# Splitting the head weights and loading the first tile's unit vectors inside the last step of the mixing stage

## The chip, the cores and the metric

The kernel runs on one core of one Trainium2 chip. The metric is device time in microseconds (us). The engines are TensorE (PE; PEld is its weight load), VectorE (DVE), ScalarE (ACT), GpSimd (POOL) and SyncE (SP, which here only issues DMAs). A "q" behind an engine's name means a DMA or another instruction issued by its sequencer. All tensors in question are float32 (`fp32r` is float32 in the form that TensorE reads).

## The reference, cut to what matters

```python
attn_r = out_r @ Wo_r.T + bo_r;  attn_i = out_i @ Wo_i.T + bo_i
R = einsum('bnd,ned->bne', attn_r, int_Wr) - einsum('bnd,ned->bne', attn_i, int_Wi)
I = einsum('bnd,ned->bne', attn_r, int_Wi) + einsum('bnd,ned->bne', attn_i, int_Wr)
...
f = cos(phase_i - phase_j) * strength            # for each pair of the N = 4 parts
sup_r = einsum('bijd,bjd->bd', f, R)             # and sup_i with I, both divided by their norm
mr = sup_r @ meas_Mr.T - sup_i @ meas_Mi.T;  mi = sup_r @ meas_Mi.T + sup_i @ meas_Mr.T
z = gelu(layernorm(sqrt(mr ** 2 + mi ** 2) @ post_W.T + post_b))
h = relu(concat([z, r_x]) @ W_top1 + b_top1);  h = relu(h @ W_top2 + b_top2);  y = h @ W_top3
```

Here B = 1024, D = 512. The cosine of a phase difference is taken from unit vectors: the mixing stage divides (R, I) by its magnitude, and the last stage multiplies and adds the unit vectors of two parts.

## The kernel before, in words

Four stages follow each other, with a barrier of all engines between them: encoder, attention, mixing, and the last one (top). Products are made from three matmuls: each operand is split into a high part (`hi`, a copy by ACT rounded to `fp32r`) and a low part (`lo`, the rest, by a subtraction of DVE or POOL, line 45), and hi*hi, hi*lo, lo*hi are summed.

**Mixing** (`mixing_stage`) has 8 steps (4 parts n times 2 halves of the batch). A step multiplies by `w_o` (the "wo" phase: PE into `wo_ps`, ACT and DVE split the result), and then goes through 4 turns t of 128 rows each. A turn is called tile i = 4 * step + t, so there are tiles 0 to 31. For each tile, PE makes three products into five banks `k_ps` and runs ahead of the rest as far as banks are free. All engines work through an order written out by hand. ACT does in turn t: `root(i-1)` (a mask and a square root, L1189 and L1190), `store_unit(i-2)` (L1200), `k1_to_sbuf(i)` (a bank to SBUF, L1170), `store(i)` (L1176), `squares(i)` (L1182). DVE does `reciprocal(i-1)` (L1269), then `combine(i)` (L1262 and L1264, R and I of tile i; one input is in PSUM). POOL does `squares_sum(i)` (L1091), `unit_vector(i)` (L1096 and L1098), and a gather of the embedding tables (L1101, an indirect DMA). In all steps but the last, ACT and DVE also split the next step's input in each turn. The last step has no next input.

**Top** (`top_stage`) goes through 8 tiles of the batch in a pipeline of four lanes. In its step 0, DVE makes six cosines (`cosine`, L1680 `pair` and L1682 `factor`) and six zero masks (`masks`, L1690) from the unit vectors `unit` and `zero`; POOL adds mask and cosine (L1525); ACT makes diagonal matrices from `strength` and the identity (L1563, L1564); PE sums weights from both into `wt_ps` (`add_weights`, L1848); ACT copies them out (`weight`, L1574), and POOL multiplies them by the states `r` (`weighted`, L1533). In step 1, DVE makes the next tile's cosines and sums the weighted states (`sum_two`, L1700). Also in step 0, the head weights (16 pieces of 128 x 512 of `w_head`, 2 of `w_top2`) come in through the buffers `sup` and `msq`, four at a time; ACT copies the high parts (L1556) and DVE subtracts the low parts, 9 of them after the third cosine and 9 after the sixth. SP issues, in this order: first tile's `zero` and `unit`, identity, four pieces, `r` of tile 0, `zero` and `unit` of tile 1, the other 14 pieces (each waits for a low part that frees its buffer), `r` of tile 1, `rows`, `tx`.

Of the kernel before, what the change touches and what calls it, by code (L numbers as in the profile page):

```python
# [939 lines left out]
def mixing_stage(nc, o_dram, w_o, b_o, w_int, r_dram, u_dram, z_dram, ids, tables, idx, strength):  # L940
# [5 lines left out]
    TILES = STEPS * T  # L946
    O_SLOTS = 4
    WO_BANKS, K_BANKS = 3, 5
# [7 lines left out]
    with ExitStack() as ctx:  # L956
# [6 lines left out]
        wo_hi, wo_lo = sb("wo_hi", [P, 2, DT, D], F32R), sb("wo_lo", [P, 2, DT, D], F32R)  # L963
        wi_hi, wi_lo = sb("wi_hi", [P, 3, DT, D], F32R), sb("wi_lo", [P, 3, DT, D], F32R)
        w_raw = sb("mix_w_raw", [P, PARTS, D], F32)
        w_sum = sb("mix_w_sum", [P, 2, D], F32)
        bo = sb("bo", [P, 2, DT], F32)
        o_raw = sb("o_raw", [P, O_SLOTS, COLS], F32)
        ot_hi, ot_lo = sb("ot_hi", [P, 2, DT, COLS], F32R), sb("ot_lo", [P, 2, DT, COLS], F32R)
# [24 lines left out]
        u_stored, z_stored = [sem("u_stored_0"), sem("u_stored_1")], sem("z_stored")  # L994

# [10 lines left out]
        def _(sp):  # L1006
# [30 lines left out]
            for step in range(1, STEPS):  # L1037
                for part in range(PARTS):
                    load_o(step, part)
                if step % HALF == 1 and step // HALF + 1 < N:  # L1040
                    for dt in range(DT):
                        load_wi(step // HALF + 1, dt)
            for slot in range(2):
# [84 lines left out]
        def _(act):  # L1128
# [72 lines left out]

            act.wait_ge(consts_in, 18)
# [3 lines left out]
            for step in range(STEPS):  # L1206
# [7 lines left out]
                for t in range(T):  # L1214
# [8 lines left out]
                    if i >= 2:  # L1223
                        store_unit(i - 2)
                    k1_to_sbuf(i)
# [8 lines left out]
        def _(dve):  # L1234
# [35 lines left out]

            dve.wait_ge(consts_in, 18)
            for part in range(PARTS):
                low_of_out(0, part)
            for step in range(STEPS):
# [7 lines left out]
                for t in range(T):  # L1282
# [77 lines left out]
def top_stage(nc, r_dram, u_dram, z_dram, t_dram, strength, w_head, w_top2, head_rows, ident_dram, y_dram):  # L1360
# [12 lines left out]
    WP = 4 * DT  # L1373
# [7 lines left out]
    with ExitStack() as ctx:  # L1381
# [5 lines left out]

        w_hi, w_lo = sb("wh_hi", [P, WP, D], F32R), sb("wh_lo", [P, WP, D], F32R)
        w2_hi, w2_lo = sb("w2_hi", [P, DT, D2], F32R), sb("w2_lo", [P, DT, D2], F32R)
# [6 lines left out]
        zero = sb("zero", [P, 2, N, D], BF16)  # L1396
        zeros = sb("zeros", [P, 2, D], BF16)
        unit = sb("unit", [P, 2, N, 2, D], F32)
# [23 lines left out]
        w_in = [sem(f"top_w_in_{stage}") for stage in range(4)]  # L1422
        w_hi_made, w_lo_made = sem("top_w_hi_made"), sem("top_w_lo_made")
# [15 lines left out]

        PIECES = WP + 2  # L1440
        STAGES = 4

        def w_piece(part, i):
            if i < WP:
# [558 lines left out]
```

## Time and profile before

| | us |
|---|---|
| median of 3 runs | 3179.37 (3179.36 to 3183.23) |
| the profiled execution | 3177.84 |
| its span | 3176.0 |
| mixing, last step: end of the wo phase on PE | about 2755.8 |
| mixing, last step: PE's last product ends | about 2789 |
| mixing: last unit vector made by POOL | 2806.4 |
| top: first instruction | 2812.8 |
| top: DVE's first cosine | 2822.7 |
| top: POOL's first weighted state | 2862.7 |
| top: DVE's first sum (`sum_two`) | 2875.6 |

Times with two decimals are starts in the profiled execution, from the start of its span. PE is busy for 94% of the span as a whole, but between 2789 and 2900 it stands nearly still: this is where the change acts. Mixing is called the time to 2812.8, top the rest (363 us).

### The profile page before, as it was taken

To read this page: it belongs to the slowest core of one execution; us is meant where nothing else is said; L and a number is where in the kernel's file an instruction comes from. 1 tells how busy PE (TensorE), PEld (TensorE's weight loads), DVE (VectorE), ACT (ScalarE), POOL (GpSimd) and SP (SyncE) were. 2 spreads that over 40 slices of the span, in tenths; PEclk is the share of its full clock that TensorE was granted. 3 is DMA by queue.
4 is the path that set the end of the run, shared out by engine and by line. 5 is a ranking of instruction groups with operands and counts; after the bars stand their busy time and mean duration, and the time that the engine had idled before them with its cause. 6 is when DMAs were issued, how large, how long until landed. Compare 5 with 4: busy or idle time off the path is not lost. (4 is left out here: it accounts for less than half of the span.)

```text
span 3176.0 us, 44884 instructions
## 1 busy us (share of the span) xinstructions
PE 2984.9 (94%) x14416; PEld 2458.0 (77%) x14416; DVE 1487.0 (47%) x1694; ACT 1468.1 (46%) x2293; POOL 1388.3 (44%) x1042
## 2 busy tenths in 40 slices
PE   8999999999999999999899999999889999936997
PEld 6888888888888888887688888888767877814666
DVE  1104433102102434200666666666567777659993
ACT  3223645423223554522656656656555445423443
POOL 4444444444444444444332343322255455336651
PEclk9999999999999999999999999999989999967998
DMA  4333333533333233333422232222152442254330
GB/s 153 96 110 95 96 110 118 175 120 113 98 100 106 95 101 119 123 119 112 134 67 66 66 93 66 68 64 64 37 176 95 156 149 93 103 192 167 127 129 7
DMA packets 236334, 339.82 MB, mean 107 GB/s; under 512 B 20432, under 2 KB 127312, under 8 KB 233040
## 3 DMA queue, kind: packets, MB, share of 16 engines
q1 hardware_dynamic: 210448, 281.76, 28.5%
q10 hardware_dynamic: 24768, 56.73, 4.6%
q8 instruction: 60, 0.98, 0.1%
q0 software_dynamic: 1024, 0.07, 0.1%
q14 instruction: 34, 0.28, 0.0%
HBM read 265.08 MB, written 73.40 MB: 107 GB/s over the span
## 5 line engine op out<-in xcount | busy, mean ns | idle before, releaser
L45 POOL TENSOR_TENSOR w_lo<-w_raw,w_hi 128x512 fp32r<-128x512 f32 x548 | 714.2, 1306 | 792.3 <-ACT w_hi L181 792.0
L181 ACT CAST w_hi<-w_raw 128x512 fp32r<-128x512 f32 x548 | 339.5, 623 | 847.7 <-PE enc_mm L40 831.8
L38 PE MATMUL enc_mm<-x_hi,w_hi 128*128 128x512 f32 x1664 | 650.3, 391 | 12.6 <-DVE x_lo L45 12.2
L40 PE MATMUL enc_mm<-x_hi,w_lo 128*128 128x512 f32 x1664 | 648.2, 390 | 0.0
L39 PE MATMUL enc_mm<-x_lo,w_hi 128*128 128x512 f32 x1664 | 648.2, 390 | 0.0
L45 POOL TENSOR_TENSOR s_lo<-s_raw,s_hi 128x512 fp32r<-128x512 f32 x128 | 161.7, 1294 | 487.4 <-ACT s_hi L533 487.4
L38 PEld LDWEIGHTS enc_mm<-x_hi,w_hi 128*128 128x128 f32 x1664 | 312.9, 188 | 79.6 <-DVE x_lo L45 12.2
L39 PEld LDWEIGHTS enc_mm<-x_lo,w_hi 128*128 128x128 f32 x1664 | 312.8, 188 | 65.4 <-issue 1.0
L40 PEld LDWEIGHTS enc_mm<-x_hi,w_lo 128*128 128x128 f32 x1664 | 312.8, 188 | 65.1
L38 PE MATMUL proj_ps<-s_hi,wq_hi 128*128 128x512 f32 x512 | 207.9, 406 | 13.0 <-POOL s_lo L45 12.0
L40 PE MATMUL proj_ps<-s_hi,wq_lo 128*128 128x512 f32 x512 | 201.3, 393 | 0.0
L38 PE MATMUL enc_mm<-h_hi,w_hi 128*128 128x512 f32 x512 | 200.9, 392 | 0.0
L39 PE MATMUL proj_ps<-s_lo,wq_hi 128*128 128x512 f32 x512 | 200.6, 392 | 0.0
L40 PE MATMUL enc_mm<-h_hi,w_lo 128*128 128x512 f32 x512 | 199.3, 389 | 0.0
L39 PE MATMUL enc_mm<-h_lo,w_hi 128*128 128x512 f32 x512 | 199.2, 389 | 0.0
L299 DVE TENSOR_TENSOR acc<-acc,norm 128x512 f32<-128x512 f32 x64 | 86.6, 1354 | 209.8 <-ACT norm L187 209.8
L315 DVE TENSOR_TENSOR acc<-acc,pre_r 128x512 f32<-128x512 f32 x32 | 31.8, 994 | 304.9 <-ACT pre_r L203 304.9
L1848 PE MATMUL wt_ps<-factor,diag 128*128 128x512 f32 x192 | 100.4, 661 | 78.6 <-POOL factor L1525 78.6
L38 PE MATMUL k_ps<-wi_hi,at_hi 128*128 128x512 f32 x384 | 153.5, 400 | 7.2 <-issue 5.4
L40 PE MATMUL k_ps<-wi_hi,at_lo 128*128 128x512 f32 x384 | 153.2, 399 | 0.0
L39 PE MATMUL k_ps<-wi_lo,at_hi 128*128 128x512 f32 x384 | 153.1, 399 | 0.0
L40 PE MATMUL proj_ps<-wq_hi,s_lo 128*128 128x256 f32 x512 | 145.0, 283 | 0.0
(215 smaller groups left out, 6252.9 us busy)
## 6 DMA issues: line engine op xcount, KB each, us to landing
w_raw<-w_enc SPq DMA_DIRECT2D x548, 256.0 KB, 2.6
s_raw<-s_both SPq DMA_DIRECT2D x128, 256.0 KB, 3.7
s_both<-s_out ACTq DMA_DIRECT2D x64, 256.0 KB, 2.2
attended<-o_sb SPq DMA_DIRECT2D x128, 128.0 KB, 2.6
o_raw<-attended SPq DMA_DIRECT2D x64, 256.0 KB, 4.2
mixed<-ri_out ACTq DMA_DIRECT2D x32, 512.0 KB, 2.6
units<-mix_unit ACTq DMA_DIRECT2D x32, 512.0 KB, 5.3
unit<-units SPq DMA_DIRECT2D x8, 2048.0 KB, 8.3
```

Source lines behind the costliest of these rows:

```text
L38: nc.tensor.matmul(out, w_hi, x_hi, start=start, stop=False, **more)
L39: nc.tensor.matmul(out, w_hi, x_lo, start=False, stop=False, **more)
L40: return nc.tensor.matmul(out, w_lo, x_hi, start=False, stop=stop, **more)
L45: return engine.tensor_tensor(lo, full, hi.bitcast(F32), ALU.subtract)
L181: nc.scalar.copy(w_hi[:, ch], w_raw[:, ch]).then_inc(w_hi_made, 1)
L299: nc.vector.tensor_tensor(acc2[:], acc2[:], norm[:, 0], ALU.add).then_inc(sq_summed, 1)
L315: nc.vector.tensor_tensor(acc[:], acc[:], pre[ENC[g]][:, f, :], ALU.add).then_inc(summed, 1)
L1848: mm = nc.tensor.matmul(wt_ps[j][:], diag[:, d], factor[:, (NP * slot + p) % COSINES], start=p == with_j[0], stop=p == with_j[-1])
```

## The change

Buffers that both stages use are allocated once, around both: `unit_0`, `zero_0` (the slot of even tiles), `head_hi`, `head_lo` (16 pieces each) and `top2_both`. In mixing, the raw weights `w_raw` now lie in `unit_0`, `wo_hi` and `wo_lo` in `head_hi`, and `ot_hi` and `ot_lo` in `head_lo`. The raw head weights get `head_raw` and `top2_raw`, which overlay `o_raw`, `w_sum` and what lies beside them.

SP issues, after its last load of `o_raw`, the loads of `zero_0` and `unit_0` (once tile 24's mask and unit vector are in DRAM), and, once the last wo product is done, the head weights in five DMAs: 1 MB (turn 0), 1 MB and 0.5 MB (turn 1), 1 MB (turn 2), 1 MB (turn 3). ACT copies the high parts of a turn's 4, 6, 4 and 4 pieces behind `store_unit(i-2)` and ahead of `k1_to_sbuf(i)`. DVE subtracts the low parts behind `reciprocal(i-1)` and ahead of `combine(i)`; in the last turn `reciprocal(30)` is also behind `combine(31)`. In top, the loads of tile 0 and of the head weights, the 18 copies and the 18 subtractions are gone, and with them the waits for them.

```diff
+    HEAD_TURNS = [[0], [1, 4], [2], [3]]
...
+        def head_pieces(t):
+            return [(g, i) for g in HEAD_TURNS[t] for i in range(DT if g < DT else 2)]
...
+            sp.wait_ge(re_lo_made, N * DT)
+            sp.wait_ge(dif_lo_made, N * DT)
+            sp.wait_ge(sum_lo_made, N * DT)
+            sp.wait_ge(z_stored, 16 * (FIRST_DONE + 1))
+            sp.dma_start(zero_0[:], z_dram[0]).then_inc(first_in, 16)
+            sp.wait_ge(u_stored[FIRST_DONE % 2], 16 * (FIRST_DONE // 2 + 1))
+            sp.dma_start(unit_0[:], u_dram[0]).then_inc(first_in, 16)
+            sp.wait_ge(wo_done, STEPS * PARTS)
+            for turn, groups in enumerate(HEAD_TURNS):
+                for group in groups:
+                    if group < DT:
+                        pieces = slice(group * DT, (group + 1) * DT)
+                        sp.dma_start(head_raw[:, pieces], w_head[:, pieces]).then_inc(head_in[turn], 16)
+                    else:
+                        sp.dma_start(top2_raw[:], w_top2.rearrange("p t n -> p (t n)")).then_inc(head_in[turn], 16)
+            sp.wait_ge(first_in, 32)
...
+            def high_of_head(t):
+                for group, i in head_pieces(t):
+                    hi, _, raw = head_piece(group, i)
+                    act.wait_ge(head_in[t], 16 * len(HEAD_TURNS[t]))
+                    nc.scalar.copy(hi, raw).then_inc(head_hi_made, 1)
...
                     if i >= 2:
                         store_unit(i - 2)
+                    if step + 1 == STEPS:
+                        high_of_head(t)
                     k1_to_sbuf(i)
...
+            def low_of_head(t):
+                first = sum(len(head_pieces(u)) for u in range(t))
+                for nth, (group, i) in enumerate(head_pieces(t)):
+                    hi, lo, raw = head_piece(group, i)
+                    dve.wait_ge(head_hi_made, first + nth + 1)
+                    low_part(nc.vector, lo, raw, hi)
...
-                    if step or t:
-                        reciprocal(step * T + t - 1)
-                    combine(step * T + t)
-            reciprocal(TILES - 1)
+                    i = step * T + t
+                    if i + 1 == TILES:
+                        low_of_head(t)
+                        combine(i)
+                        reciprocal(i - 1)
+                        reciprocal(i)
+                    else:
+                        if i:
+                            reciprocal(i - 1)
+                        if step + 1 == STEPS:
+                            low_of_head(t)
+                        combine(i)
...
-            load_u(0, 0)
             sp.dma_start(ident[:], ident_dram).then_inc(ident_in, 16)
-            for i in range(PIECES):
-                if i >= STAGES:
-                    sp.wait_ge(w_lo_made, i - STAGES + 1)
...
-                sp.dma_start(w_stage(i), src).then_inc(w_in[i % STAGES], 16)
-                if i == STAGES - 1:
-                    load_r(0, 0)
-                    load_u(1, 1)
+            load_u(1, 1)
+            load_r(0, 0)
             load_r(1, 1)
...
-                if isinstance(s, int) and s == 0:
-                    high_of_w(range(PIECES))
...
-                if begins:
-                    low_of_w(range(PIECES // 2))
...
-                if begins:
-                    low_of_w(range(PIECES // 2, PIECES))
```

**DVE, the last step's turns (tiles 28 to 31).** `mix_unit` is written by `reciprocal`, `ri_out` by `combine`. Before:

```order
602 L1269 RECIPROCAL mix_unit<-mix_unit 128x512
603 L1262 TENSOR_TENSOR ri_out<-ri_out,k_ps 128x512
604 L1264 TENSOR_TENSOR ri_out<-ri_out,k_ps 128x512
605 L1269 RECIPROCAL mix_unit<-mix_unit 128x512
...
611 L1269 RECIPROCAL mix_unit<-mix_unit 128x512
612 L1262 TENSOR_TENSOR ri_out<-ri_out,k_ps 128x512
613 L1264 TENSOR_TENSOR ri_out<-ri_out,k_ps 128x512
614 L1269 RECIPROCAL mix_unit<-mix_unit 128x512
```

The same place now:

```order
602 L1317 RECIPROCAL mix_unit<-mix_unit 128x512
603 L45 TENSOR_TENSOR head_lo<-head_raw,head_hi 128x512 x4
604 L1310 TENSOR_TENSOR ri_out<-ri_out,k_ps 128x512
605 L1312 TENSOR_TENSOR ri_out<-ri_out,k_ps 128x512
606 L1317 RECIPROCAL mix_unit<-mix_unit 128x512
607 L45 TENSOR_TENSOR head_lo<-head_raw,head_hi 128x512 x4
608 L45 TENSOR_TENSOR top_both<-top_raw,top_both 128x512 x2
...
614 L1312 TENSOR_TENSOR ri_out<-ri_out,k_ps 128x512
615 L45 TENSOR_TENSOR head_lo<-head_raw,head_hi 128x512 x4
616 L1310 TENSOR_TENSOR ri_out<-ri_out,k_ps 128x512
617 L1312 TENSOR_TENSOR ri_out<-ri_out,k_ps 128x512
618 L1317 RECIPROCAL mix_unit<-mix_unit 128x512 x2
```

Four, six and four subtractions have come between a reciprocal and the combine behind it, and in the last turn four of them and the combine stand ahead of the last two reciprocals.

**DVE, top's step 0.** Before, nine subtractions of head weights (`wh_lo`, `w_lo`) stood at each of two places:

```order
622 L1680 TENSOR_TENSOR pair<-unit 128x1024
623 L1682 TENSOR_TENSOR factor<-pair 128x512
624 L45 TENSOR_TENSOR wh_lo<-sup,wh_hi 128x512 x2
...
628 L45 TENSOR_TENSOR wh_lo<-sup,wh_hi 128x512
629 L1690 TENSOR_TENSOR zeros<-zero 128x512 x2
...
638 L1690 TENSOR_TENSOR zeros<-zero 128x512
639 L45 TENSOR_TENSOR wh_lo<-sup,wh_hi 128x512
...
643 L45 TENSOR_TENSOR w_lo<-sup,w_hi 128x512 x2
644 L1680 TENSOR_TENSOR pair<-unit 128x1024
```

Now the cosines and masks follow each other, and the second tile's begin (number 638) right behind them:

```order
626 L1711 TENSOR_TENSOR pair<-unit 128x1024
627 L1713 TENSOR_TENSOR factor<-pair 128x512
628 L1721 TENSOR_TENSOR zeros<-zero 128x512 x2
629 L1711 TENSOR_TENSOR pair<-unit 128x1024
...
637 L1721 TENSOR_TENSOR zeros<-zero 128x512
638 L1711 TENSOR_TENSOR pair<-unit 128x1024
```

All 18 subtractions have left this place.

## Rows read from the trace of the kernel before

**Rows 1.** The page's 40 equal slices (79.4 us each): PE, and its granted clock.

```profile
PE   8999999999999999999899999999889999936997
PEclk9999999999999999999999999999989999967998
```

**Rows 2.** The chain that ended last, mixing's end to 2863: start, us, what.

```profile
2813.18 9.48 DMA unit<-units
...
2830.29 6.62 DMA sup<-w_head
```

**Rows 3.** Timeline of DVE, last mixing step: start, us, engine, line, instruction [idle before <-releaser].

```profile
2764.97 0.63 DVE L1262 TENSOR_TENSOR ri_out<-ri_out,k_ps 128x512 f32<-128x512 f32 x1
...
2773.90 0.63 DVE L1262 TENSOR_TENSOR ri_out<-ri_out,k_ps 128x512 f32<-128x512 f32 x1
...
2783.86 0.63 DVE L1262 TENSOR_TENSOR ri_out<-ri_out,k_ps 128x512 f32<-128x512 f32 x1
...
2790.55 3.35 DVE L1269 RECIPROCAL mix_unit<-mix_unit 128x512 f32<-128x512 f32 x1 [5.33 <-ACT mix_unit L1190]
2793.82 0.63 DVE L1262 TENSOR_TENSOR ri_out<-ri_out,k_ps 128x512 f32<-128x512 f32 x1
```

**Rows 4.** Timeline of ACT: end of the wo phase, tiles 30 and 31, top's first copies.

```profile
2755.83 0.69 ACT L1154 ACTIVATE at_hi<-wo_ps,bo 128x512 fp32r<-128x512 f32 x1 [1.53 <-PE wo_ps L40]
...
2785.69 1.06 ACT L1182 ACTIVATE mix_unit<-ri_out 128x1024 f32<-128x1024 f32 x1 [4.07 <-DVE ri_out L1264]
...
2789.81 0.70 ACT L1190 ACTIVATE mix_unit<-mix_unit,mix_tiny 128x512 f32<-128x512 f32 x1
...
2790.87 0.58 ACT L1170 COPY ri_out<-k_ps 128x512 f32<-128x512 f32 x1 [0.36 <-ACT mix_unit L1190]
...
2826.46 1.12 ACT L1556 CAST wh_hi<-sup 128x512 fp32r<-128x512 f32 x2
```

**Rows 5.** Timeline of POOL: gather and tile 30's sum, tile 31's second product.

```profile
2786.84 0.98 POOL L1101 DMA_INDIRECT strength<-tbl,idx  x1
2787.84 1.31 POOL L1091 TENSOR_TENSOR mix_unit<-mix_unit 128x512 f32<-128x512 f32 x1
...
2805.18 1.26 POOL L1098 TENSOR_TENSOR mix_unit<-ri_out,mix_unit 128x512 f32<-128x512 f32 x1
```

**Rows 6.** Timelines of POOL and DVE in mixing's step 6: a gather, a sum, two subtractions.

```profile
2730.61 0.99 POOL L1101 DMA_INDIRECT strength<-tbl,idx  x1
2731.62 1.29 POOL L1091 TENSOR_TENSOR mix_unit<-mix_unit 128x512 f32<-128x512 f32 x1
...
2731.06 3.02 DVE L45 TENSOR_TENSOR ot_lo<-o_raw,ot_hi 128x512 fp32r<-128x512 f32 x2 [2.07 <-ACT ot_hi L1146]
```

**Rows 7.** Timeline of DVE in top, steps 0 and 1.

```profile
2829.58 1.28 DVE L45 TENSOR_TENSOR wh_lo<-sup,wh_hi 128x512 fp32r<-128x512 f32 x2
...
2842.30 0.75 DVE L1690 TENSOR_TENSOR zeros<-zero 128x512 bf16<-128x512 bf16 x2
...
2853.05 0.68 DVE L45 TENSOR_TENSOR wh_lo<-sup,wh_hi 128x512 fp32r<-128x512 f32 x1
...
2866.67 3.18 DVE L1680 TENSOR_TENSOR pair<-unit 128x1024 f32<-128x1024 f32 x1
...
2875.56 3.36 DVE L1700 TENSOR_TENSOR sup<-unit 128x1024 f32<-128x1024 f32 x1
```

**Rows 8.** Timeline of ACT, then of POOL, in top: weights copied, last factor, weighted states.

```profile
2861.87 1.84 ACT L1574 ACTIVATE wt<-wt_ps,strength 128x512 f32<-128x512 f32 x3
...
2853.28 1.47 POOL L1525 TENSOR_TENSOR factor<-zeros,factor 128x512 f32<-128x512 bf16 x1 [1.03 <-DVE zeros L1690]
2862.68 9.37 POOL L1533 TENSOR_TENSOR unit<-states,wt 128x1024 f32<-128x1024 f32 x3 [7.93 <-issue]
```

**Rows 9.** DMA share and rate while tile 0's unit vectors load (columns: engines, PEclk, DMA).

```profile
2812.80:2822.70 9.90, 0.00 (x0) 0.00 (x0) 0.01 (x1) 0.00 (x0) 0.10 (x1) 0.50 0.90 338
```

**Rows 10.** DMA issues from 2823 to 2862: a transfer of 1 MB, us to landing.

```profile
rows<-head_rows SPq DMA_DIRECT2D x1, 1024.0 KB, 12.1
```

More of the change, by code:

```diff
@@ L994, in mixing_stage, with head_piece @@
         u_stored, z_stored = [sem("u_stored_0"), sem("u_stored_1")], sem("z_stored")
+        head_in = [sem(f"head_in_{turn}") for turn in range(T)]
+        head_hi_made, first_in = sem("head_hi_made"), sem("first_in")
+        def head_piece(group, i):
+            if group < DT:
+                return tuple(of[:, group * DT + i] for of in (head_hi, head_lo, head_raw))
+            half = slice(i * D, (i + 1) * D)
+            return top2_both[:, 0, half], top2_both[:, 1, half], top2_raw[:, half]
+        def head_pieces(t):
+            return [(g, i) for g in HEAD_TURNS[t] for i in range(DT if g < DT else 2)]
         def wait_unit(engine, i, step):
@@ L1386, in sem @@
             return ctx.enter_context(nc.semaphore(name))
-        w_hi, w_lo = sb("wh_hi", [P, WP, D], F32R), sb("wh_lo", [P, WP, D], F32R)
-        w2_hi, w2_lo = sb("w2_hi", [P, DT, D2], F32R), sb("w2_lo", [P, DT, D2], F32R)
+        w2_hi, w2_lo = (top2_both[:, part].rearrange("p (t n) -> p t n", n=D2) for part in range(2))
         rows = sb("rows", [P, 3 * D + 2 * D2], F32)
@@ L1532, in weighted @@
                 by = wt[:, j % WEIGHTS].unsqueeze(1).broadcast_to([P, 2, D])
-                nc.gpsimd.tensor_tensor(unit[:, slot, j], r[:, slot, j], by, ALU.mult).then_inc(wz_made, 1)
+                nc.gpsimd.tensor_tensor(unit[slot][:, j], r[:, slot, j], by, ALU.mult).then_inc(wz_made, 1)
             def step(s, slot, t0, t1, t2, t3):
@@ L1679, in cosine @@
                     dve.wait_ge(cos_made, 2 * nth)
-                nc.vector.tensor_tensor(pair[:], unit[:, slot, a], unit[:, slot, b], ALU.mult).then_inc(cos_made, 1)
+                nc.vector.tensor_tensor(pair[:], unit[slot][:, a], unit[slot][:, b], ALU.mult).then_inc(cos_made, 1)
                 dve.wait_ge(cos_made, 2 * nth + 1)
@@ L1699, in sum_two @@
                     dve.wait_ge(ssq_made, i)
-                nc.vector.tensor_tensor(sup[:], unit[:, slot, 0], unit[:, slot, 1], ALU.add).then_inc(sup_made, 1)
+                nc.vector.tensor_tensor(sup[:], unit[slot][:, 0], unit[slot][:, 1], ALU.add).then_inc(sup_made, 1)
             def sum_third(i, slot):
@@ L1704, in sum_third @@
                 dve.wait_ge(sup_made, 3 * i + 1)
-                nc.vector.tensor_tensor(sup[:], sup[:], unit[:, slot, 2], ALU.add).then_inc(sup_made, 1)
+                nc.vector.tensor_tensor(sup[:], sup[:], unit[slot][:, 2], ALU.add).then_inc(sup_made, 1)
             def sum_fourth(i, slot):
@@ L1709, in sum_fourth @@
                 dve.wait_ge(sup_made, 3 * i + 2)
-                nc.vector.tensor_tensor(sup[:], sup[:], unit[:, slot, 3], ALU.add).then_inc(sup_made, 1)
+                nc.vector.tensor_tensor(sup[:], sup[:], unit[slot][:, 3], ALU.add).then_inc(sup_made, 1)
             def norm_inverse(i):
@@ L1763, in step @@
             def step(s, slot, t0, t1, t2, t3):
-                begins = isinstance(s, int) and s == 0
                 if t3:
@@ L1859, in measurement @@
             def measurement(i, part):
-                pe.wait_ge(w_lo_made, PIECES)
                 pe.wait_ge(st_lo_made, 3 * i + 3)
```

73 lines of the change are left out of this document (35 added, 38 removed).

## The prediction, made before the changed kernel ran

> **What bounds the kernel now.** I read the page first, for where PE is not the bound. PE is busy in nine tenths of nearly every slice, but three slices near the end fall to 6, 3 and 6 tenths, and its granted clock with them [rows 1]: the end of mixing and the first steps of top. The chain of waits says what stands there: DVE waits 9.48 us for tile 0's unit vectors, then in step 0 on head weights, 6.62 us in one piece [rows 2]. So here the time is set by loads and by the subtractions of DVE; PE has nothing to do. Before that, from about 2765, PE has run ahead (its last product ends near 2789), and the end of mixing is set by a loop that each tile goes through: squares (ACT), sum (POOL), mask and root (ACT), reciprocal (DVE), then combine (DVE) and the next squares. The reader should see it in the starts of combine, which are the ends of the reciprocals: 2764.97, 2773.90, 2783.86, 2793.82 [rows 3]. The loop costs 8.93 us a tile; from tile 29 on it is 9.96, because POOL's gather delays the sum: the squares of tile 30 end at 2786.75 [rows 4] and the sum starts at 2787.84 [rows 5], so 1.0 us there is slack of the squares. The last reciprocal is followed by two POOL products, to 2806.44 [rows 5].
>
> So the change moves work off one serial stretch (top's step 0) and onto another (the last turns of mixing), where DVE's new work stands inside the loop. The time is the difference of two shifts.
>
> **What the last mixing step gains in length.** ACT's copies: four take about 2.2 us (1.12 for two) [rows 4]. In turns 0 to 2 they run while DVE makes a reciprocal of 3.35 us [rows 3], and ACT only waits there. I cost them at nothing. DVE's subtractions come behind the reciprocal and ahead of combine, so each is in the loop. One takes 0.6 us alone (1.28 for two, the end of the second counted in full) [rows 7]. But POOL starts its two products of `unit_vector` at the same moment, and the gather behind them. Another place shows what that does [rows 6]. Two subtractions of DVE were issued at 2731.06, during a gather (from 2730.61) and ahead of a POOL sum that ended at 2732.91. They ended at 2734.08, 1.17 us after the sum, which is two subtractions alone. So the first waited for gather and sum, and POOL lost nothing. combine (one input in PSUM) does not wait: it takes 0.63 beside POOL's products [rows 3]. In top, DVE gets one instruction in between two of POOL's: a `pair` takes 3.18 instead of some 1.2 beside the weighted states [rows 7, 8]. I take it that DVE and POOL alternate. Then subtractions, two products of 1.3 and (turns 1 and 2) a gather of 1.0 add up ahead of combine:
>
> turn 0: 4 x 0.6 + 2.6 = 5.0. Turn 1: 6 x 0.6 + 2.6 + 1.0 = 7.2, less the slack of 1.0, 6.2. Turn 2: 4 x 0.6 + 2.6 + 1.0 - 1.0 = 5.0.
>
> Turn 3: the reciprocal of tile 30 started at 2790.55 [rows 3]. Now the copies start where the bank's copy did, at 2790.87 [rows 4]. The first subtraction can follow 0.6 later, four end at 2793.9 (POOL has nothing to do, it waits for this reciprocal), combine adds 1.3, and the reciprocal starts at 2795.2: 4.7 later. All behind it (two products, gather, tile 31's sum, root, reciprocal, products) is serial and moves with it.
>
> Sum: 5.0 + 6.2 + 5.0 + 4.7 = 20.9 us. Bounds: if subtractions and POOL ran without waits, 2.4 + 2.6 + 1.4 + 4.7 = 11.1. Upwards, 23, if turn 0's transfer is late (below). I take 20.9, since these are the same instruction on the same engine beside the same POOL work.
>
> The rule on this place: the Trainium skill ("SBUF — State Buffer", Who interferes with whom) says that a DVE instruction with two SBUF inputs contends with a GpSimd instruction that reads SBUF, and that the loser waits for the whole of it; but it infers that `tensor_tensor` leaves descriptor generation alone, since that needs only the write interface. By the second half the gather would not count, and the sum would be 1.0 smaller in turns 1 and 2, 18.9, for 3166.7 us. The trace speaks against that half [rows 6]: had the gather let the first subtraction pass, it would have been done by 2731.7, and only one would be left behind the sum.
>
> **The transfers and the waits.** SP can issue turn 0's 1 MB when the last wo product is done, 2755.8 [rows 4]. DVE wants the first high part at 2765.0, so the transfer may land until 2764.4, 8.6 us. At 338 GB/s [rows 9] 1 MB takes 3.1 us plus start and receipt; the longest 1 MB of the trace took 12.1 us, behind several MB of others [rows 10]. Here nothing of SP is ahead of it but tile 0's 2.5 MB, which go out in step 6. I take it as hidden. At 12.1 us it would land at 2768.3; subtractions would end at 2771.3, not 2770.0 (POOL's products are past by then), 1.3 us more. Later turns have 10 us more each. Behind ACT's wait for a transfer are queued the bank's copy, the store and the squares of the tile. PE is not reached: its last product waits for the bank that tile 30's combine frees, at about 2801, and ACT wants it behind the copies of turn 3, 8 us later.
>
> **What top gains.** Let S be its first instruction (2812.8). Gone are the wait for unit vectors (9.9 us to DVE's first cosine at 2822.69, the end of the 9.48 [rows 2]) and both blocks of subtractions with their waits, from 2829.58 to 2842.30 and from 2853.05 to just ahead of the first weighted state at 2862.68 [rows 7, 8]. Then DVE's step 0 is what is left: 7.0 us to the end of the third cosine and 10.75 for the rest (2842.30 to 2853.05) [rows 7], so 17.7. POOL ends its last factor 1.7 behind that (2854.75) [rows 8]: S + 19.4. What is late next? The first weighted state wants that, a weight from ACT and the states of tile 0. ACT's weights were held by its copies until 2861.87 [rows 8]; with those gone they are only behind PE, which ends the fourth pair ahead of the last factor. The states are behind 64 KB and 2.5 MB in SP's queue: 4.8 MB in decimal units at 338 GB/s [rows 9] are 14.1 us, and 2 more for start and receipt: S + 16. So the first weighted state starts at S + 19.4 where it was at S + 49.9 (2862.68) [rows 8]: 30.5 us. DVE reaches tile 1's first cosine 1.7 us ahead of it (before, together), which takes one `pair` and `factor` out of the contention behind it; I count 1.1 of that. 31.6 us for `sum_two` and all that follows; the next load (tile 2) starts behind the sums and moves along. Bounds: 27, if tile 0's states share the queue with tile 1's (S + 22.5) and the start of the stage costs 1.5 us that was hidden in the wait; 33.
>
> **The sum.** 20.9 - 31.6 = -10.7. The profiled execution was 3177.84 (span 3176.0), 1.5 under the median, so 3167.1 beside it, and 3168.7 beside the median of 3179.37.
>
> **The rivals.**
> 1. *DVE is not held by POOL.* For: DVE starts first, at the end of its reciprocal, some 0.15 us ahead of POOL. If it keeps its turn until all subtractions are through, POOL's products come later and the loop goes through POOL: turn 0 +2.4, turn 1 +3.4, turn 2 +2.2, turn 3 +4.7, together 12.7, for 3160.5. Without any waits it is 11.1, for 3158.9. Against: the two subtractions that waited [rows 6], and the alternation in top [rows 7].
> 2. *Top's loads become the bound.* Before, loads were under way while the weights were split; now 2.5 MB and 2 MB stand between S and the first weighted state. For: a margin of only 3.4 us. Against: the rate of 338 GB/s [rows 9]. At the lower bound of 27 and mixing's 20.9 to 23: -6 to -4, for 3173.3 to 3175.4.
> 3. *Slower.* Turn 0's transfer comes late and holds ACT's queue, and DVE's combine behind it, with everything later. Each us beyond 2767 costs one. To eat the gain and 0.2% it must land at 2784, 28 us after its issue; at 2786 the time would be 3188. Against: 12.1 us is the longest 1 MB of the trace [rows 10].
> 4. *The change does nothing*: top's step 0 takes as long as it did, because another wait stands behind that of the weights. I found none by name; it would leave +20.9, 3200. It has hardly a chance.
>
> **How the numbers follow.** Forecast as summed, 3165 to 3173: 50%. Rival 1: 25%. Rival 2, or between it and no change: 20%. Slower (3 and 4): 4%. What a measurement can tell from no change is 0.2%, 6.4 us. Under 3173.0 lie the first two cases and a little of the third: faster 0.76, same 0.20, slower 0.04. The range takes in both bounds: 11.1 - 33 = -21.9 (3157.5) to 23 - 27 = -4 (3175.4), to 3176.5 with the spread of the runs.
>
> **What would show it.** Starts of the four combines of the last step at about 2770, 2786, 2801 and 2810, against 2765, 2774, 2784 and 2794. Subtractions of head weights of 1.3 to 1.9 us where a POOL product runs, 0.68 in turn 3. Rival 1 shows as 0.68 throughout and POOL products of 2 us and more. Top's first instruction at 2834, its first weighted state 19.4 us later and `sum_two` at S + 31. DVE must show no wait for DMA at S. I am wrong if ACT waits for `w_head` in turn 0, if the weighted states wait for `mixed`, or if PE's products of tiles 30 and 31 become what ACT waits for.

## The result

The changed kernel takes 3164.25 us (median of 5 runs, 3160.14 to 3165.33) against 3179.77 for the kernel before (3179.36 to 3183.23): a ratio of 0.9946, with a 95% interval of 0.9931 to 0.9960. That is 15.5 us less, where 10.7 less was forecast. The profiled execution took 3164.25, its span (from the first to the last instruction) 3162.5.

The page's first lines, to be read against [rows 1]:

```profile
span 3162.5 us, 44859 instructions
## 1 busy us (share of the span) xinstructions
PE 2976.1 (94%) x14416; PEld 2454.8 (78%) x14416; DVE 1492.1 (47%) x1694; ACT 1466.8 (46%) x2293; POOL 1391.2 (44%) x1042
...
PE   8999999999999999999799999999979999947997
...
PEclk9999999999999999999999999999989999968999
```

The gap in PE's work, two slices of 3 and 6 tenths in [rows 1] (the prediction speaks of three, which is a misreading), is now 4 and 7: shorter, and not gone. ("Nearly still" was too strong for the kernel before: there PE was busy for 36.8 of the 111 us between 2789 and 2900.) The engines' busy times are nearly what they were (DVE has 5.1 us more, PE 8.8 less, of 1487.0 and 2984.9); nothing became cheaper, only its place changed.

Where the time went is best read in three stretches, since the first 2755 us differ by several us from run to run (more on this at the end of the part on the prediction). The first stretch is the time up to ACT's last read of the wo phase, "last step" goes from there to the first instruction of the last stage, and "top" is the rest.

| | last step | top | first weighted state after top's start | `sum_two` after top's start |
|---|---|---|---|---|
| before | 57.0 | 363.2 | 49.9 | 62.7 |
| changed | 75.7 | 331.3 | 19.9 | 31.6 |

So mixing's last step became 18.7 us longer and top 31.9 shorter. DVE's rows of the last step, to be read against [rows 3] (start, us, engine, line, instruction, and in brackets the idle time before it and who ended it):

```profile
2764.60 4.62 DVE L45 TENSOR_TENSOR head_lo<-head_raw,head_hi 128x512 fp32r<-128x512 f32 x4
2769.15 0.68 DVE L1310 TENSOR_TENSOR ri_out<-ri_out,k_ps 128x512 f32<-128x512 f32 x1
...
2779.19 4.56 DVE L45 TENSOR_TENSOR head_lo<-head_raw,head_hi 128x512 fp32r<-128x512 f32 x4
2783.67 1.28 DVE L45 TENSOR_TENSOR top_both<-top_raw,top_both 128x512 fp32r<-128x512 f32 x2
2784.88 0.67 DVE L1310 TENSOR_TENSOR ri_out<-ri_out,k_ps 128x512 f32<-128x512 f32 x1
...
2793.82 4.61 DVE L45 TENSOR_TENSOR head_lo<-head_raw,head_hi 128x512 fp32r<-128x512 f32 x4
2798.35 0.67 DVE L1310 TENSOR_TENSOR ri_out<-ri_out,k_ps 128x512 f32<-128x512 f32 x1
...
2804.93 2.49 DVE L45 TENSOR_TENSOR head_lo<-head_raw,head_hi 128x512 fp32r<-128x512 f32 x4 [5.19 <-ACT head_hi L1246]
2807.35 0.68 DVE L1310 TENSOR_TENSOR ri_out<-ri_out,k_ps 128x512 f32<-128x512 f32 x1
```

Four subtractions take 4.6 us in turns 0 to 2 and 2.49 in turn 3. The difference is POOL: in turn 3 it waits for the reciprocal that stands behind them. In the others it makes its two products at the same time. Turn 0's four subtractions one by one (timeline of DVE, in windows of one instruction each):

```profile
2764.60 0.63 DVE L45 TENSOR_TENSOR head_lo<-head_raw,head_hi 128x512 fp32r<-128x512 f32 x1
2765.15 1.78 DVE L45 TENSOR_TENSOR head_lo<-head_raw,head_hi 128x512 fp32r<-128x512 f32 x1
2766.85 1.78 DVE L45 TENSOR_TENSOR head_lo<-head_raw,head_hi 128x512 fp32r<-128x512 f32 x1
2768.55 0.68 DVE L45 TENSOR_TENSOR head_lo<-head_raw,head_hi 128x512 fp32r<-128x512 f32 x1
```

Two of the four are long, and each of these ends 0.55 us behind a product of POOL (2766.38 and 2768.07). So the engines take turns, as the prediction had assumed. The products are longer too, 1.6 instead of 1.3 us; turn 1's rows show it, with the gather behind them:

```profile
2779.35 1.58 POOL L1136 TENSOR_TENSOR mix_unit<-ri_out,mix_unit 128x512 f32<-128x512 f32 x1 [4.84 <-DVE mix_unit L1317]
2781.01 1.59 POOL L1138 TENSOR_TENSOR mix_unit<-ri_out,mix_unit 128x512 f32<-128x512 f32 x1
2782.75 1.26 POOL L1141 DMA_INDIRECT strength<-tbl,idx  x1 [0.15 <-issue]
```

One thing is there that the prediction did not have. The squares of tile 28 overwrite the buffer of tile 26's unit vector, so they waited for the store of that vector, past the 2770.55 at which combine was done (timeline of ACT):

```profile
2772.08 1.06 ACT L1222 ACTIVATE mix_unit<-ri_out 128x1024 f32<-128x1024 f32 x1 [7.59 <-DMA units<-mix_unit]
```

The landing times of all 32 of these stores, from the view of their line, have a longest of 10.9 us (issued at 2761.09, landed at 2772.0), where the longest was 6.3 before:

```profile
DMA to landing us min/median/max: 2.7/5.4/10.9
```

In top, DVE starts with the barrier and waits for no transfer, and the weighted states and `sum_two` come as soon as masks and factors allow (timeline of DVE and POOL, to be read against [rows 7, 8]):

```profile
2831.20 1.23 DVE L1711 TENSOR_TENSOR pair<-unit 128x1024 f32<-128x1024 f32 x1 [9.33 <-PEq L961]
...
2862.76 3.36 DVE L1729 TENSOR_TENSOR sup<-unit 128x1024 f32<-128x1024 f32 x1
...
2849.07 2.01 POOL L1567 TENSOR_TENSOR factor<-zeros,factor 128x512 f32<-128x512 bf16 x1 [1.03 <-DVE zeros L1721]
2851.03 8.82 POOL L1575 TENSOR_TENSOR unit<-states,wt 128x1024 f32<-128x1024 f32 x3
```

### The profile page after: what moved, and what is told of

It reads as the page before. It is cut to its first block and busy times, and to the rows that moved or that the text cites. A ratio compares the mean times of both kernels' runs of the same rounds, so it can differ in the third digit from the quotient of the medians.

```text
span 3162.5 us, 44859 instructions
## 1 busy us (share of the span) xinstructions
PE 2976.1 (94%) x14416; PEld 2454.8 (78%) x14416; DVE 1492.1 (47%) x1694; ACT 1466.8 (46%) x2293; POOL 1391.2 (44%) x1042
## 5 line engine op out<-in xcount | busy, mean ns | idle before, releaser
L38 PE MATMUL proj_ps<-wq_hi,s_hi 128*128 128x256 f32 x512 | 145.0, 283 | 0.0
```

Source lines behind the costliest of these rows:

```text
L38: nc.tensor.matmul(out, w_hi, x_hi, start=start, stop=False, **more)
```

## The experiments

The theory at this point: the cost of 18.7 us is that of the place, since the subtractions stand inside the loop that sets the end of mixing; contention with POOL makes 2.1 us of each of turns 0 to 2. The rivals are contention wherever the subtractions stand, the gather, the late store, and the order in the last turn. Where a ratio or a median is given, a kernel ran several times; the others ran once. The stretches of the table are read in one profiled execution of each kernel, and they, not the whole times, are what the experiments compare. With the head weights in mixing, the first weighted state comes 19.87 or 19.88 us and `sum_two` 31.60 or 31.61 us behind top's start in every run whose first tile is loaded early. With them in top, the first weighted state comes after 49.8 to 51.2 us, and what follows `sum_two` takes 298.0 to 301.1 us over all runs, so top as a whole is good to 3 us only. All edits are to the changed kernel unless it is said otherwise.

**The subtractions behind combine.**

```diff
-                    if i + 1 == TILES:
-                        low_of_head(t)
-                        combine(i)
-                        reciprocal(i - 1)
-                        reciprocal(i)
-                    else:
-                        if i:
-                            reciprocal(i - 1)
-                        if step + 1 == STEPS:
-                            low_of_head(t)
-                        combine(i)
+                    if i:
+                        reciprocal(i - 1)
+                    combine(i)
+                    if step + 1 == STEPS:
+                        low_of_head(t)
+            reciprocal(TILES - 1)
```

> The changed kernel with the 18 subtractions of head weights moved behind combine in each turn of the last mixing step, and the last two reciprocals back in their old places. Nothing else changes: same transfers, same copies, same work. In the changed kernel the last step (end of the wo phase to the first instruction of the last stage) took 75.7 us, against 57.0 before, 18.7 more. Theory (their place inside the loop costs it): DVE stands idle for 4 to 5 us behind each combine, so the subtractions fit there, turn 3 too; the last step is back at 57 to 60 us and the time falls by 15 to 18 us, to 3146 to 3149. Rival (it is the port shared with POOL, wherever they stand): the subtractions now hold POOL's gather and sum, 0.6 us each; 18 of them bring back up to 10.8 us, a last step of 66 to 68 us, a time of 3154 to 3157.

Measured: 3155.8 us (ratio to before 0.9929, 0.9912 to 0.9945), last step 65.9 us, top 329.6. The step is 9.8 us shorter than in the changed kernel, and that falls between theory and rival, next to the rival's numbers. But the timelines of DVE and ACT give another reason than the rival's:

```profile
2769.62 0.69 DVE L1312 TENSOR_TENSOR ri_out<-ri_out,k_ps 128x512 f32<-128x512 f32 x1
...
2777.38 1.06 ACT L1222 ACTIVATE mix_unit<-ri_out 128x1024 f32<-128x1024 f32 x1 [8.56 <-DMA units<-mix_unit]
```

And the landing times of the unit vectors' stores in this kernel:

```profile
DMA to landing us min/median/max: 2.7/5.3/11.8
```

combine of tile 28 ends at 2770.31, and the squares could follow at 2770.76, as far behind it as in other turns. They start at 2777.38: 6.6 us of the 8.9 that are left over the step of before are the wait for one store. With the subtractions in the loop only 1.1 us of it had shown.

**The head transfers held back.** Is it the head transfers that make the store late? This edit to the changed kernel issues the 3.5 MB of turns 1 to 3 only behind the store:

```diff
             for turn, groups in enumerate(HEAD_TURNS):
+                if turn:
+                    sp.wait_ge(u_stored[0], 16 * (TILES // 2 - 2))
                 for group in groups:
```

> The changed kernel with the head transfers of turns 1 to 3 (3.5 MB) issued only once tile 26's unit vector has been stored; turn 0's stays where it is. In the changed kernel that store (issued at 2761.09) took 10.9 us to land and the squares of tile 28 waited for it until 2772.08, 1.1 us beyond what combine would allow. Theory (the store's receipt comes late because head transfers are ahead of it on the same DMA engines): it lands within 6 us, the squares of tile 28 start about 0.4 us behind combine, the last step is 1.1 us shorter, span 3161.4. Rival (the store is slow for another reason, its source or its place in DRAM): it still takes over 9 us and the wait stays.

Measured: last step 74.5 us, 1.2 shorter (top 331.2). The squares of tile 28 start 0.47 us behind combine's end, 2775.52, and combine, not a DMA, ended ACT's idle time (timeline of ACT):

```profile
2775.99 1.06 ACT L1224 ACTIVATE mix_unit<-ri_out 128x1024 f32<-128x1024 f32 x1 [6.56 <-DVE ri_out L1314]
```

The stores of the last step land in 3.8 us or less (the view of the tile in that stretch):

```profile
DMA to landing us min/median/max: 2.7/2.8/3.8
```

Tile 26's store lands in 2.7 us. So the transfers ahead of it had made it late: 1 MB of them does not do it, and 4.5 MB do. The span, 3166.2, was not lower than the changed kernel's, but the whole difference lies ahead of the last step (it begins at 2760.45 instead of 2755.5) in code that the edit does not touch.

**Both edits: the subtractions behind combine, and the head transfers held back.**

> Two edits to the changed kernel: the subtractions behind combine, and the head transfers of turns 1 to 3 held back until tile 26's unit vector is stored. The gathers stay. With the first edit alone the last mixing step took 65.9 us and the squares of tile 28 waited 6.6 us beyond combine for the store of tile 26 (11.8 us to landing). Theory (that store is what was left of the change's cost): landing under 4 us, the step takes 59 to 60 us, 2 to 3 more than before the change. Rival (something else holds the squares): the step stays above 63 us.

Measured: last step 60.4 us, top 332.7, span 3153.3. 3.4 us are left over the 57.0 of before. Of the 18.7 us that the change had cost, 15.3 were the place of the subtractions and the store that their cover hid. Tile 26's store lands in 2.8 us, as expected. But the 3.5 MB held back are now ahead of the next one: tile 27's, issued at 2775.35, takes 7.4, and the squares of tile 29 wait for it. combine of tile 29 ends at 2781.01, and they could follow at 2781.46 but start 1.4 us later:

```profile
2782.87 1.06 ACT L1224 ACTIVATE mix_unit<-ri_out 128x1024 f32<-128x1024 f32 x1 [3.30 <-DMA units<-mix_unit]
```

Not all of the 1.4 is cost. With the subtractions alone behind combine, tile 27's store lands in 2.8 us, and there turn 1's six subtractions hold the next reciprocal instead: from the reciprocal of tile 28 to that of tile 29 it takes 11.07 us (2781.21 to 2792.28), against 11.61 here. So some 0.5 of the 3.4 us are the late store's.

**The last turn's order alone.**

```diff
                     if i + 1 == TILES:
+                        reciprocal(i - 1)
                         low_of_head(t)
                         combine(i)
-                        reciprocal(i - 1)
                         reciprocal(i)
```

> The changed kernel with the last turn's order alone undone: reciprocal of tile 30 first, then four subtractions, combine of tile 31, reciprocal of tile 31. The prediction put 4.7 us on that turn (measured 4.65). Theory: the reciprocal of tile 30 is no longer late, but the subtractions stand between it and combine as in the other turns, 4.6 us, and tile 31's squares then hold the sum; the sum of tile 31 starts 10.8 us behind the root of tile 30 instead of 11.8, so the last step takes 74.7 us instead of 75.7. Rival (the order was the cost): 71 us.

Measured: last step 74.6, so 1.0 us, as the theory has it. The order of the last turn was not what cost; ahead of combine the four subtractions cost 3.6 us in the one order and 4.6 in the other.

**The gathers of the last two steps early.**

```diff
-                    gather(step, t)
+                    if step < STEPS - 2:
+                        gather(step, t)
+                    if STEPS - 4 <= step < STEPS - 2:
+                        gather(step + 2, t)
```

> The changed kernel with the gathers of steps 6 and 7 of mixing issued in steps 4 and 5 (two in each turn there, none in the last two steps). Theory 1, as the prediction had it (a gather holds a subtraction of DVE): step 6's pairs of subtractions that took 3.02 and 2.82 us fall to 2.4 or less, and turns 1 and 2 of the last step lose up to 1 us each. Theory 2 (a subtraction passes a gather that starts behind it; the trace of the changed kernel has 4.55, 5.69 and 4.53 us for 4, 6 and 4 subtractions, no more with a gather than without): no change in turns 1 and 2. Both: turn 3 gets shorter by 1.0 us, since the gather stands there between tile 30's product and tile 31's sum. Span 3161.5 by theory 2, 3159.5 by theory 1.

Measured: last step 71.9, 3.8 less. Both theories had missed most of that. Turns 1 and 2 of the last step did not change (4.56 and 1.28, then 4.61 us, as above), so theory 2 is right there. But in step 6 the gather does hold DVE. This row is the pair of subtractions of [rows 6], which took 3.02 us and had a gather ahead of it:

```profile
2737.17 1.99 DVE L45 TENSOR_TENSOR head_lo<-o_raw,head_lo 128x512 fp32r<-128x512 f32 x2 [2.07 <-ACT head_lo L1189]
```

1.03 us less, the gather's 0.99. In step 6 the gather had begun first. In the last step it is issued while DVE is at its subtractions, and then it is the gather that gets longer (1.26 instead of 0.99). The order decides who waits, as the Trainium skill says for the shared ports in general ("SBUF — State Buffer", Who interferes with whom). The same section infers that descriptor generation and `tensor_tensor` leave each other alone. Neither row bears that out for this gather; but the gather also reads its indices (`idx`) from SBUF, and no run has a DMA of POOL that doesn't, so which part of it holds DVE stays open.

The rest of the 3.8 is at the end of the stage. POOL's last product ends at 2830.55 here and at 2824.54 in the changed kernel, and the last stage begins (first memset of POOL):

```profile
2833.81 0.10 POOL L1562 MEMSET eps_ln<- 128x1 f32 x1 [3.26 <-POOLq L961]
```

That is 3.26 us behind it, against 6.62 (2831.16). The last gather, issued behind the last unit vector, had held the stage's end by 3.4 us, before the change too. In the changed kernel's trace it lands at 2828.04, 0.7 us behind the last store (2827.30), and only then does POOL's queue begin its drain ahead of the barrier, 2.67 us; with the gather gone the drain is over when the last store has landed. Turn 3 gave 1.2, and the wait for tile 26's store took 0.7 back. The span was 3166.5, since two gathers a turn made steps 4 and 5 longer: the wo phase of step 6 ends 66.2 us behind that of step 5, instead of 60.2.

**The same in the kernel before.**

> The kernel before the change, with one edit: the gathers of steps 6 and 7 of mixing are issued in steps 4 and 5. Theory (from the run with the gathers early on top of the change, whose stage ended 3.3 us after POOL's last product instead of 6.6, and from the slack of 1.0 us that the gather left to the squares): three periods of 9.96 become 8.93, and the end is 3.4 earlier; the last step takes 50.5 us instead of 57.0. Rival (the stage's end was set by the unit vectors' last store, which lands 2.7 us after its issue, and only the periods shrink): 54 us.

Measured: last step 50.8, top 363.2, span 3175.2. The theory holds for the step, and the steps ahead became 5 us longer.

**All three edits.**

> Three edits to the changed kernel together: the subtractions behind combine in each turn of the last mixing step, the head transfers of turns 1 to 3 held back until tile 26's unit vector is stored, and the gathers of steps 6 and 7 issued in steps 4 and 5. The last mixing step took 57.0 us before the change, 75.7 with it, 65.9 with the subtractions behind combine alone, 71.9 with the gathers alone, 74.5 with the split transfers alone. Theory (the late store costs 6.6 us where the subtractions are out of the loop, the gathers cost 3.4 us at the stage's end and about 1 us a turn, and both are independent): 65.9 - 6.6 - 3.4 - 2 to 3 = 53 to 54 us, and with 330 us for the last stage some 35 us under the kernel before, a ratio of 0.989. Rival (with gather and store out of the way DVE's own work is next, since turn 1 has six subtractions behind combine): 57 to 59 us, a ratio of 0.990 to 0.991.

Measured: 3153.61 us (0.9922, 0.9909 to 0.9936), last step 55.2, top 331.1. The step was nearer to the theory's 53 to 54 than to the rival's, but the wo phase of the last step ended at 2767.2, 7 us later than in the run with two edits (2760.2): what the gathers gave at the end they took in steps 4 and 5, where they now stand. Both expectations for the whole time missed that.

**The first tile's load late.**

```diff
-            sp.wait_ge(z_stored, 16 * (FIRST_DONE + 1))
-            sp.dma_start(zero_0[:], z_dram[0]).then_inc(first_in, 16)
-            sp.wait_ge(u_stored[FIRST_DONE % 2], 16 * (FIRST_DONE // 2 + 1))
-            sp.dma_start(unit_0[:], u_dram[0]).then_inc(first_in, 16)
...
-            sp.wait_ge(first_in, 32)
...
+            load_u(0, 0)
             sp.dma_start(ident[:], ident_dram).then_inc(ident_in, 16)
```

> The changed kernel without its early load of the first tile's mask and unit vector: they load as the first two transfers of the last stage, as before the change; the head weights stay in the mixing stage. Theory (the two parts add up): the last stage's DVE waits 9.5 to 9.9 us for them and all that follows moves by as much: first weighted state 29.5 us after the stage's first instruction instead of 19.9, span 3162.5 + 9.9 = 3172.4. That would make the head weights' part alone worth 21.3 - 18.7 = 2.6 us, a fifth of the gain. Rival (the load is hidden behind something else in the first step, the identity or the states): less than 5 us, span under 3168.

Measured: last step 75.7 (the same), top 340.8, 9.5 more. The first weighted state comes 28.6 us behind top's start and `sum_two` 40.3, both 8.7 later than in the changed kernel, somewhat less than the theory's 9.5 to 9.9. DVE waits for the load with nothing beside it; the row stands 8.8 us behind top's first instruction (2831.98):

```profile
2840.77 1.23 DVE L1706 TENSOR_TENSOR pair<-unit 128x1024 f32<-128x1024 f32 x1 [17.88 <-DMA unit<-units]
```

So the two parts of the change are of very different worth. Up to `sum_two`, the early load gives 8.7 us and costs the last mixing step nothing. The head weights give 31.1 - 8.7 = 22.4 and cost 18.7: 3.7 us.

**The gather between the sum and the unit vector.** On top of the two edits (subtractions behind combine, head transfers held back), in all steps; turn 3 of a step that isn't the last keeps its gather at the end:

```diff
                         squares_sum(step * T + t)
+                        gather(step, t)
                         unit_vector(step * T + t)
-                    gather(step, t)
+                    else:
+                        gather(step, t)
```

> The changed kernel with the subtractions behind combine, the head transfers of turns 1 to 3 held back until tile 26's unit vector is stored, and POOL's gather put between the sum of squares and the unit vector of its turn (in all steps), where POOL waits 4.8 us for the reciprocal. With the first two edits the last mixing step took 60.4 us; with the gathers of steps 6 and 7 moved to steps 4 and 5 as well, 55.2, but steps 4 to 6 became some 7 us longer. Theory (the gather costs the loop 1.0 us a tile and the stage's end 3.2 us only by its place): the last step takes 54 to 55 us and no other step gets longer, so the time falls to 5 us under the 3155 of the two edits, 3149 to 3151, a ratio of 0.9905. Rival (a gather beside DVE's reciprocal or PSUM work delays these, or the unit vectors): last step 58 us or more.

Measured: 3138.45 us (median of 4, 3135.36 to 3143.5; ratio 0.9866, 0.9850 to 0.9883), 41 us under the kernel before and 26 under the changed one. Last step 55.2, top 331.5. No step is longer: the last wo phase ends at 2754.9. The subtractions now fill what was DVE's idle time; turn 2's rows:

```profile
2781.93 3.35 DVE L1321 RECIPROCAL mix_unit<-mix_unit 128x512 f32<-128x512 f32 x1 [0.85 <-ACT mix_unit L1234]
2785.21 0.63 DVE L1314 TENSOR_TENSOR ri_out<-ri_out,k_ps 128x512 f32<-128x512 f32 x1
2785.87 0.69 DVE L1316 TENSOR_TENSOR ri_out<-ri_out,k_ps 128x512 f32<-128x512 f32 x1
2786.47 4.70 DVE L45 TENSOR_TENSOR head_lo<-head_raw,head_hi 128x512 fp32r<-128x512 f32 x4
2791.43 3.35 DVE L1321 RECIPROCAL mix_unit<-mix_unit 128x512 f32<-128x512 f32 x1 [0.25 <-ACT mix_unit L1234]
...
2788.32 1.71 POOL L1133 TENSOR_TENSOR mix_unit<-mix_unit 128x512 f32<-128x512 f32 x1
2790.17 1.26 POOL L1143 DMA_INDIRECT strength<-tbl,idx  x1
```

Four subtractions take as long as they did ahead of combine, 4.7 us, since POOL's second product and sum run beside them. But they stand where DVE was idle: the next reciprocal starts 0.25 us behind them. A period, from one reciprocal to the next, is 9.50 us (2781.93 to 2791.43), where the changed kernel has 14.6 (turns 0 and 1) and the kernel before 9.96, or 8.93 without a gather.

Against the 50.9 us that the kernel before takes with the same gather (next run), 4.3 us of the head weights' cost are left. Turns 0, 2 and 3 cost 0.5 to 0.6 each, with POOL's longer sum (1.71 instead of 1.3). Turn 1's period is 11.61, 2.7 more than 8.93. Its six subtractions are over 0.85 us before the next reciprocal (first of the rows above), so it isn't they that end it. The squares of tile 29 start 1.5 us late, since tile 27's unit vector takes 7.6 us to be stored behind the 3.5 MB (combine of tile 29 had ended at 2775.77):

```profile
2777.72 1.06 ACT L1226 ACTIVATE mix_unit<-ri_out 128x1024 f32<-128x1024 f32 x1 [3.40 <-DMA units<-mix_unit]
```

Ahead of that, 0.8 us are ACT's six copies. The prediction costed the copies at nothing, and in the changed kernel the subtractions cover them. Here nothing does: `k1_to_sbuf` stands behind them, and combine of tile 29 starts 4.04 us behind the start of the reciprocal instead of 3.27. If the store were in time, the six subtractions would be the next limit, at most 0.85 us below the 11.61.

**The gather's place in the kernel before.**

> The kernel before the change with the gather alone moved between the sum of squares and the unit vector of its turn. It tells what of the best version is due to the gather's place and not to the head weights. Theory: last mixing step 50.8 us instead of 57.0 (as with the gathers of the last two steps moved early), no other step longer, last stage unchanged at 363 us; time 6 us lower, ratio 0.998. Rival: under 2 us, since the periods shrink but PE's products or the last store then set the end.

Measured: 3170.81 us (0.9971, 0.9959 to 0.9984), last step 50.9, top 361.9. The step is as the theory has it. The whole gain of 8.8 is larger than the 6.1 of the last step. The steps ahead were shorter in the profiled execution too (427.7 us from ACT's first read of the wo phase to the last one's, 433.8 before), but 432.3 in that of the best version. Steps 4 and 6, from one wo phase to the next, take 59.0 and 59.2 us here, 59.7 and 59.7 in the best version and 60.3 and 60.2 before, so a part of it is likely the gather's; each is one execution.

By whole times, then, some 9 of the best version's 41 us are the gather's place, and 32 the head weights and the first tile, which gave 15.5 in the change as it was made. By the two stretches alone the best version gains 33.5 us (55.2 + 331.5 against 57.0 + 363.2): 6.1 by the gather and 27.4 by the rest, against 13.2 for the change as it was made. The stretches are what the experiments explain; the difference between the two counts lies ahead of the last step.

## Why the prediction was right, and where it was off

*The bound and the shape.* Right: one serial stretch became shorter and another longer, and PE set the length of neither. The four combines came at 2769, 2785, 2798 and 2807 (predicted 2770, 2786, 2801, 2810), top's first instruction at 2831 (2834), the first weighted state 19.87 us behind it (19.4), `sum_two` at 31.6 (31).

*Turn by turn in mixing*, from the starts of combine and reciprocal:

| turn | predicted | measured | of it |
|---|---|---|---|
| 0 | 5.0 | 5.7 | subtractions 4.55, wait for the store 1.1 |
| 1 | 6.2 | 4.7 | subtractions 5.69, slack 1.0 |
| 2 | 5.0 | 3.5 | subtractions 4.53, slack 1.0 |
| 3 | 4.7 | 4.65 | |
| sum | 20.9 | 18.5 | and 0.2 at the stage's end |

The sum was 2.2 us too high, since three terms of it were off in size. First, a POOL product holds DVE for less than its own duration: (4.55 - 4 x 0.6) / 2 = 1.07 us, not 1.3. That is 0.5 a turn. Second, the gather was counted with 1.0 in turns 1 and 2. The reading behind it was right (with the gather gone, the pair of [rows 6] takes 1.99 instead of 3.02), but it was carried to a place where the gather comes second, and there it costs nothing. The alternative that the prediction weighed and turned down, 18.9 us and 3166.7, was the better number. Third, the 1.1 us of the store was not in the sum at all. The prediction looked at whether the transfers are in time for those who read them, and not at what they do to a small store on the same DMA engines for which someone waits. In the changed kernel this cost little, since the subtractions covered most of it; it is 6.6 us once they are moved. That it cost only 1.1, and that it offset part of the first two errors, was luck.

*Top.* 31.9 us against 31.6. The first weighted state came 30.0 us earlier behind top's start (predicted 30.5), `sum_two` 31.1 (31.6). The other 0.8 of the 31.9 lies behind `sum_two`, within what equal code differs by there, so 0.3 from the forecast is closer than the reasoning was. The margin of the states of tile 0 held: they landed at 2845.19, 14.0 us behind top's start (predicted 16), and no engine waited for a load. The 7.0 us that the prediction read to the end of the third cosine are 6.9 (2822.69 to 2829.58), and its upper bound of 33 has no working.

*The whole.* By spans 13.6 less (-0.4 ahead of the last step, +18.7, -31.9), against 10.7. By medians it is 15.5. The 2 us between the two are within what equal code differs by, and they were not settled. The median of 3164.25 lies just under the 3165 to 3173 that the forecast counted as its own case, towards rival 1; but rival 1's mechanism did not occur.

*The rivals.* DVE kept its turn in none of turns 0 to 2: each POOL product got in between two subtractions (0.63, 1.78, 1.78, 0.68 in turn 0). Loads did not become top's bound. Turn 0's transfer was in time: ACT's copies started at 2761.83, right behind its root.

*The time ahead of the last step.* The time from mixing's first read of wo to its last differs by up to 4 us between runs in which nothing of these steps was edited (432.5 to 436.5), and the stages ahead by another 4. Whole times of two single runs are therefore not compared here below some 6 us. The granted clock goes with it. Over this time its mean is 0.99 or 1.00 in the three runs with 432.5 to 433.8 us, and 0.97 or 0.98 in the four with 436.0 to 436.5. These are the rows of mixing's step 1, the changed kernel first, then the one with the subtractions behind combine; the program is the same here (stretch, its us, then busy time and count of PE, PEld, DVE, ACT and POOL, granted clock, DMA share, GB/s):

```profile
2341.66:2400.32 58.66, 55.97 (x241) 45.31 (x242) 38.84 (x37) 25.16 (x39) 23.41 (x19) 1.00 0.39 133
2342.18:2402.41 60.23, 57.51 (x241) 46.43 (x242) 39.03 (x37) 25.16 (x40) 23.42 (x19) 0.97 0.38 130
```

The same 241 matmuls take 1.5 us more, and the step 1.6, at the lower mean: for a part of the step the clock was at its lower level. Why it falls in one run and not in another stays open.

## What to carry to other kernels

Before work is moved "beside" a stage whose engine looks idle, find the loop that sets the stage's end and put the work behind the loop's own instruction on that engine, not ahead of it: the same 18 subtractions cost 18.7 us ahead of combine and 3.4 to 4.3 behind it, with tile 26's store out of the way (60.4 against 57.0, 55.2 against 50.9). Ask of each transfer that is moved what small store with a waiting reader it will run beside, and hold the bulk back until that store is done. Then look at the next store: holding 3.5 MB back for tile 26's made the one of tile 27 late, by 1.4 to 1.5 us for the squares behind it and some 0.5 us for the step. An operation that nobody waits for (the gather) belongs where its engine waits anyway, and not last in a stage.

## What the runs showed of the hardware that was not expected

- A DVE subtraction with two SBUF inputs and a POOL `tensor_tensor` alternated instruction by instruction. Each POOL product then took 1.6 us instead of 1.3, a subtraction that waited for one 1.78 instead of 0.68, and four subtractions beside two products 4.6 instead of 2.49.
- An indirect DMA on POOL held such a subtraction for its 0.99 us where it began first (3.02 against 1.99 us for a pair), and took 1.26 instead of 0.99 where it came second.
- A 512 KB store from ScalarE's queue that lands in 2.7 to 2.8 us by itself took 10.9 to 11.8 us with 4.5 MB of loads just issued on SyncE's queue, and landed 0.2 us behind the last of these (2772.0 against 2771.8 in the changed kernel, 2777.3 against 2777.1 with the subtractions behind combine). With 1 MB of them issued 5.6 us ahead it took 2.7 to 2.8 us, and the next one, with 3.5 MB issued 6.8 us ahead, 7.4 to 7.6. The Trainium skill ("DMA: Bandwidth & Descriptors", Queues, rings and completion order) says that a transfer's semaphore comes only after every earlier write of the same DMA engine, over all its queues; the numbers agree with that, and sharing of the engines between the two queues would explain part of them as well. No run here tells the two apart.
- A gather issued as the last thing of a stage kept the barrier 3.1 to 3.4 us longer than the stores did (6.4 to 6.6 us from POOL's last product to the next stage, against 3.2 to 3.3 without). In the changed kernel 2.67 us of it were POOL's drain, which began only when the gather had landed.
- The same 241 matmuls of a step that PE sets took 55.97 us at a granted clock of 1.00 and 57.51 at 0.97.
